# Expert vectors b2 and gamma: written to all partitions by TensorE from 16 short lines instead of two broadcast loads

**Trace summary.** The page is one execution under the profiler, slowest core; times in us unless marked ns, Lnnn a source line. Parts: engine busy times, 40 slices in busy tenths (PEclk is TensorE's granted clock), DMA queues, the critical chain, the costliest instruction groups (busy, mean ns, idle before and its releaser), DMA issues.

```text
span 814.3 us, 10700 instructions
## 1 busy us (share of the span) xinstructions
PE 707.2 (87%) x3108; PEld 404.3 (50%) x3109; DVE 480.8 (59%) x1249; ACT 275.8 (34%) x350; POOL 143.4 (18%) x135
## 2 busy tenths in 40 slices
PE   3899888887999999999995599999990799999980
PEld 2573323332445456666664366566650444666660
DVE  4219999997881222232145557777773782376876
ACT  4429888881113112121221122222220443123310
POOL 5000000000000000000000157777755700000000
PEclk9978999999999999999997589999996799999995
DMA  8500000002100000000018924333425810000102
GB/s 315 207 0 1 2 1 1 1 1 105 52 0 27 0 1 27 27 10 18 27 39 275 406 69 129 109 124 103 127 71 180 274 47 0 2 1 0 53 1 103
DMA packets 29582, 59.69 MB, mean 73 GB/s; under 512 B 3457, under 2 KB 9473, under 8 KB 29154
## 3 DMA queue, kind: packets, MB, share of 16 engines
q1 hardware_dynamic: 23410, 41.53, 14.2%
q0 software_dynamic: 4400, 14.42, 5.9%
q10 hardware_dynamic: 1728, 3.15, 1.0%
HBM read 44.67 MB, written 14.42 MB: 73 GB/s over the span
## 4 chain that ended last, share of the span: by engine, by line
PE 63%; DVE 12%; issue 10%; DVEq 7%; DMA 4%; ACT 2%; SPq 1%
PE ps L722 6%; PE ps L826 6%; DVEq L1244 5%; PE ps L887 5%; PE ps L685 5%; PE ps L708 5%; PE ps L844 5%; PE ps L901 5%; PE ps L736 4%; PE ps L735 4%; PE ps L919 3%; PE ps L918 3%; DVE counts L1248 3%; PE ps L587 3%; DMA arena<-in_ffn_gamma_dram 2%
## 5 line engine op out<-in xcount | busy, mean ns | idle before, releaser
L984 ACT ACTIVATE arena<-arena,img_bias 128x1536 f32<-128x1536 f32 x72 | 111.3, 1573 | 17.4 <-PE ps L616 16.2
L507 POOL DMA_INDIRECT work<-tokens_dram,tok x24 | 23.7, 989 | 449.3 <-DVE tok L1476 443.8
L942 ACT ACTIVATE work_r<-counts 128x1536 fp32r<-128x1536 uint16 x24 | 35.5, 1483 | 132.8 <-PE ps L736 74.9
L628 PE MATMUL ps<-arena 128*128 128x288 bf16 x384 | 65.8, 294 | 16.0 <-DVE counts L1248 15.2
L826 PE MATMUL ps<-arena,work 128*128 x248 | 64.1, 404 | 6.6 <-issue 5.1
L628 PEld LDWEIGHTS ps<-arena 128*128 128x128 bf16 x384 | 30.8, 98 | 77.8 <-DVE arena L1238 36.9
L1238 DVE TENSOR_TENSOR arena<-arena,win 128x2304 bf16<-128x2304 int16 x48 | 64.9, 1351 | 0.0
L1417 DVE SCALAR_TENSOR_TENSOR arena<-ps,arena 128x512 f32<-128x512 f32 x12 | 8.3, 691 | 95.8 <-PE ps L736 95.8
L616 PE MATMUL ps<-arena,work 128*32 128x384 f32 x576 | 62.9, 510 | 0.3 <-DVE loose L1266 0.3
L735 PE MATMUL ps<-rows_hi,work_r 128*128 128x512 f32 x144 | 61.1, 424 | 0.0
L918 PE MATMUL ps<-rows_hi,work_r 128*128 128x512 f32 x144 | 60.5, 420 | 0.0
(11 more groups left out here) (240 smaller groups left out, 1114.0 us busy)
## 6 DMA issues: line engine op xcount, KB each, us to landing
expert_rows_dram<-work SPq DMA_DIRECT2D x31, 256.0 KB, 2.0
arena<-in_x_dram SPq DMA_DIRECT2D x6, 1024.0 KB, 8.3
arena<-in_w_dram SPq DMA_DIRECT2D x1, 4096.0 KB, 19.8
tokens_dram<-arena ACTq DMA_DIRECT2D x12, 256.0 KB, 2.0
out_dram<-arena SPq DMA_DIRECT2D x3, 1024.0 KB, 4.3
arena<-in_wim_dram SPq DMA_DIRECT2D x1, 2048.0 KB, 14.7
arena<-in_wap_dram SPq DMA_DIRECT2D x1, 2048.0 KB
arena<-in_w_dram SPq DMA_DIRECT2D x1, 2048.0 KB, 8.3
```

The costliest lines, as they stand in the source:

```text
L628: last = mm(ps[:, 2 + (q // GC) % 4, 0:WW], oh_lo[pair % 4][:, a, :, c], oh_win[pair % 4][:, a, :, c], start=(q % GC == 0), stop=(q % GC = ...
L984: nc.scalar.activation(tanh_t[u][:, m, :], node_proj[:, m, :], ACT.Tanh, bias=img_bias[:, m, bass.ds(r, 1)]).then_inc(tanh_sb, 1)
```

**Old kernel.**

| | us |
|---|---|
| median of 3 runs (lowest, highest) | 815.58 (815.06, 817.87) |
| the profiled execution, and its span | 816.16, 814.3 |
| busy: TensorE matmul, VectorE, ScalarE, GpSimd | 707.2, 480.8, 275.8, 143.4 |

**Computes.**

```python
logits = xf @ router_w
gate_vals, idx = jax.lax.top_k(logits, K)
gates = jax.nn.softmax(gate_vals, axis=-1)
out = jnp.zeros_like(xf)
for e in range(E):
    h = jax.nn.relu(xf @ w1[e] + b1[e]) @ w2[e] + b2[e]
    y = _layernorm(xf + h, gamma[e], beta[e])
    w = jnp.sum(jnp.where(idx == e, gates, 0.0), axis=-1)
    out = out + w[:, None] * y
```

**Modification.** The two broadcast loads of b2 and gamma are dropped. Instead, 16 lines of 512 values (8 of b2, 8 of gamma) are loaded near the start of the program into 16 partitions beside `beta_sb` (`few_sb`). For line i, TensorE multiplies a one-hot column of the identity, broadcast to 128 columns, with the 16 lines, which puts line i on all partitions of PSUM bank 0; ScalarE copies it to its place in `spread_row`. The next line waits until that copy is done (`spread_sb`). Line 0 is placed ahead of the last route group, line 1 behind it, lines 2 to 6 behind the count matmuls, line 7 between the two slot groups, lines 8 to 10 behind them, lines 11 to 15 behind the first six beta matmuls. VectorE's first b1 now waits for b1 alone, GpSimd's first b2 for 8 lines, its first gamma for 16. `few_sb` shares a tile with `beta_sb`, and `key_i` moves into the scratch tile `work`. `evac` is the copy from PSUM on ScalarE; all operands of the new matmuls are f32.

```diff
...
+    SPREAD = (1, 2, 7, 8, 11)
...
+        spread_row = at(AH + NE * FC * D + NE * F, 2 * NE * D)
...
-        key_i = sb("key_i", [P, 48], I32)
+        key_i = work[:, 256:304].bitcast(I32)
...
-        beta_sb = sb("beta_sb", [4 * NE, D])
+        beta_few = sb("beta_few", [6 * NE, D])
+        beta_sb, few_sb = beta_few[0:4 * NE, :], beta_few[4 * NE:6 * NE, :]
...
             sp.dma_start(rw_sb[:], router.rearrange("(k p) n -> p k n", p=P)).then_inc(gnnw_in, 16)
+            sp.dma_start(few_sb[0:NE, :], b2).then_inc(few_in, 16)
+            sp.dma_start(few_sb[NE:2 * NE, :], ffn_gamma).then_inc(few_in, 16)
...
-            sp.dma_start(b1_row, b1.partition_broadcast(P)).then_inc(ffn_rows_in, 16)
+            sp.dma_start(b1_row, b1.partition_broadcast(P)).then_inc(b1_in, 16)
             sp.wait_ge(router_ps, len(GROUPS))
             for i in range(XR):
                 sp.wait_ge(xf_out[i], 16 * NB // XR)
             sp.dma_start(w1v[:, 0:w1_cut], w1d[:, 0:w1_cut]).then_inc(w1_in, 16)
-            sp.dma_start(b2_row, b2.partition_broadcast(P)).then_inc(ffn_rows_in, 16)
-            sp.dma_start(gamma_row, ffn_gamma.partition_broadcast(P)).then_inc(ffn_rows_in, 16)
...
             def scale(j):
                 e = pool.value_load(chunk_e[0:1, j:j + 1], min_val=0, max_val=NE - 1)
+                if j == 0:
+                    pool.wait_ge(spread_sb, 2 * NE)
                 pool.wait_ge(yu_ready, j + 1)
...
                 if j == 0:
-                    pool.wait_ge(ffn_rows_in, 48)
+                    pool.wait_ge(spread_sb, NE)
...
-            for b in (NB - 2, NB - 1):
-                turn_group(b, b + 1)
-                route_group(b, b + 1)
+            def spread_rows(i0, i1):
+
+                for i in range(i0, i1):
+                    if i >= 1:
+                        pe.wait_ge(spread_sb, i)
+                    mm(ps[:, 0, :], ident[4 * NE:6 * NE, 4 * NE + i:4 * NE + i + 1].to_broadcast([2 * NE, P]), few_sb, start=True,
+                       stop=True).then_inc(spread_ps, 1)
+
+            turn_group(NB - 2, NB - 1)
+            route_group(NB - 2, NB - 1)
+            turn_group(NB - 1, NB)
+            pe.wait_ge(few_in, 32)
+            pe.wait_ge(out_read, NB)
+            spread_rows(0, SPREAD[0])
+            route_group(NB - 1, NB)
+            spread_rows(SPREAD[0], SPREAD[1])
...
             last.then_inc(pos_ps, 1)
-
+            spread_rows(SPREAD[1], SPREAD[2])
 
             for k in range(TOPK):
+                if k == 1:
+                    spread_rows(SPREAD[2], SPREAD[3])
                 pe.wait_ge(slot_oh, k + 1)
...
             last.then_inc(slot_ps, 1)
-
+            spread_rows(SPREAD[3], SPREAD[4])
...
             pe.wait_ge(tok_ready, 2)
             gate_beta(0, 6)
+            spread_rows(SPREAD[4], 2 * NE)
             pe.wait_ge(w1_in, 48)
             pe.wait_ge(w2_in, 16)
...
+            def spread_out(i0, i1):
+                for i in range(i0, i1):
+                    act.wait_ge(spread_ps, i + 1)
+                    evac(spread_row[:, i * D:(i + 1) * D], ps[:, 0, :]).then_inc(spread_sb, 1)
+
             for b in (NB - 2, NB - 1):
                 norm_group(b, b + 1)
                 turned_group(b, b + 1)
+            spread_out(0, SPREAD[1])
             act.wait_ge(gate_diff, 1)
             nc.scalar.activation(gate_e[:], gate_d[:], ACT.Exp).then_inc(gate_exp, 1)
+            spread_out(SPREAD[1], SPREAD[4])
...
                 evac(gate_T[0:4 * NE, j * 512:(j + 1) * 512], ps[0:4 * NE, 6 + t % 2, :]).then_inc(tr_sb, 1)
+            spread_out(SPREAD[4], 2 * NE)
 
             tokens_out(0, 0, None)
...
-            dve.wait_ge(ffn_rows_in, 48)
+            dve.wait_ge(b1_in, 16)
             hidden_bias(0, 0, None)
...
```

More of the change, by code:

```diff
@@ L283, in gnn_moe_kernel @@
         w2_in = sem("w2_in")
-        ffn_rows_in = sem("ffn_rows_in")
+        b1_in = sem("b1_in")
+        few_in = sem("few_in")
+        spread_ps = sem("spread_ps")
+        spread_sb = sem("spread_sb")
         l1w_in = sem("l1w_in")
@@ L494, in _ @@
             pool.iota(iota_i[:], pattern=[[1, P]], base=0, channel_multiplier=0).then_inc(consts_ready, 1)
-            pool.iota(key_i[:], pattern=[[0, 3], [1, 16]], base=-32, channel_multiplier=0).then_inc(consts_ready, 1)
+            pool.iota(key_i, pattern=[[0, 3], [1, 16]], base=-32, channel_multiplier=0).then_inc(consts_ready, 1)
             pool.iota(iota_pi[:], pattern=[[1, 1]], base=0, channel_multiplier=1).then_inc(consts_ready, 1)
@@ L1208, in _ @@
             v.tensor_copy(iota_f[:], iota_i[:])
-            v.tensor_copy(first_key[:], key_i[:])
+            v.tensor_copy(first_key[:], key_i)
             v.memset(one_f[:], 1.0)
@@ L1368, in _ @@
             v.tensor_scalar(odd_i, iota_pi[:], NE.bit_length() - 1, 1, ALU.logical_shift_right, ALU.bitwise_and)
-            link(v.tensor_copy(beta_r[:], beta_sb[:]))
+            link(v.tensor_copy(beta_r[:], beta_sb))
             v.tensor_copy(odd_part[:, 0:1], odd_i)
-            link(v.tensor_tensor(beta_sb[:], beta_sb[:], beta_r[:].bitcast(F32), ALU.subtract))
+            link(v.tensor_tensor(beta_sb, beta_sb, beta_r[:].bitcast(F32), ALU.subtract))
             v.tensor_scalar(odd_part[:, 1:2], odd_part[:, 0:1], -1.0, 1.0, ALU.mult, ALU.add)
-            link(v.tensor_scalar(beta_sb[:], beta_sb[:], odd_part[0:4 * NE, 0:1], None, ALU.mult))
+            link(v.tensor_scalar(beta_sb, beta_sb, odd_part[0:4 * NE, 0:1], None, ALU.mult))
             v.scalar_tensor_tensor(out=beta_r[:], in0=beta_r[:].bitcast(F32), scalar=odd_part[0:4 * NE, 1:2],
-                                   in1=beta_sb[:], op0=ALU.mult, op1=ALU.add).then_inc(beta_ready, 1)
+                                   in1=beta_sb, op0=ALU.mult, op1=ALU.add).then_inc(beta_ready, 1)
             v.tensor_copy(iota_b, iota_f[:])
@@ L1701 @@
         'router': g['L0_ffn_router_w'], 'w1': g['L0_ffn_w1'], 'b1': g['L0_ffn_b1'].reshape(-1),
-        'w2': g['L0_ffn_w2'], 'b2': g['L0_ffn_b2'].reshape(-1),
-        'ffn_gamma': g['L0_ffn_gamma'].reshape(-1), 'ffn_beta': g['L0_ffn_beta'],
+        'w2': g['L0_ffn_w2'], 'b2': g['L0_ffn_b2'],
+        'ffn_gamma': g['L0_ffn_gamma'], 'ffn_beta': g['L0_ffn_beta'],
         'w_self': g['L1_gnn_w_self'].T, 'w_neigh': g['L1_gnn_w_neigh'].T,
```

**Estimate beforehand.** The prediction took loads to bound the stretch before, and routing plus 16 lines after: 6.7 us later, 3 us more for half-clock lines, about 1.5 us back, summed as 8 us more, giving 823.5 us, range 818 to 832.

**Effect.** The kernel now needs 2.5% more time.

| | before | after |
|---|---|---|
| median, us (4 runs each on the same chip) | 815.32 | 835.72 |
| profiled execution, its span, us | 816.16, 814.3 | 836.1, 834.2 |
| ratio after to before, 95% interval | | 1.0247 [1.0215, 1.028] |

The account below looks back on a forecast made before the run.

Parts of the forecast that it names:

- The lines become the path in place of the gamma load: Routing up to the first b1 addition: with both loads, 4 MB, gone, the chain runs through routing and the 16 lines.
- One line takes 1.9 us: Each line through one bank: 1.05 us matmul, 0.60 us copy, about 0.25 us handovers; 30 us in all.
- push the count matmuls by about 1 us: In the routing, lines 0 and 1 delay the count matmuls, which ended at 443.62 us before, by about 1 us.
- Three or four lines run at half clock: Among the 16 lines on TensorE, three or four cost 0.85 us more each, 3 us in all.
- The forecast's milestones: Expected ends in the routing: five lines at 453.3 us, three more at 460.8 us, the last five at 474.5 us.
- Turning tokens, copy and hidden matmuls take 3.0 us: First chunk, behind the last line at 474.5 us: with hidden matmuls of 1.73 us, done at 477.5 us.
- a warm TensorE gives back 1.5 us in the first chunks: First expert chunks: TensorE, warm by then, saves about 1.5 us.
- Gate turns and beta matmuls take about 5 us: Behind the three lines ending at 460.8 us: about 5 us once their inputs wait for them, ending at 465.8 us.
- It would not be slower if a line took nearer 1.4 us: With matmul and handovers nearer 1.4 than 1.9 us, lines end at about 468 us and the time is about 814.5 us.
- Before, the stretch is bound by loads: Kernel before: the chain of waits runs through the gamma load until 470.0 us, the first b1 addition right after, at 470.82.

**Why the prediction was right in direction and wrong in size.**

The main cause of the measured outcome: 16 lines stand in TensorE's program order, ahead of the routing's and the first chunk's own matmuls, each of them two f32 instructions and then a wait for a copy, and 14 of the 16 ran wholly at half clock, 2.76 us a turn where one follows another. With only lines 0 and 8 written (every chunk then uses line 0 of each table) the kernel took 815.22 us in place of 835.72. With every line kept, but alternating between two banks and contracting over 128 rows, it took 815.17 us: the waits for the copies were mostly gone, and the granted clock of the stretch from 445 to 451 us was 0.95, where it was 0.50 with the change.

The two parts can be told apart by the time from VectorE's addition of the last message block to the first b1 addition, 59.1 us with the change. The second bank alone, with the clock still at 0.50, made it 51.2 us; 128 rows on top of that, with the clock up, made it 41.0 us. A line of 128 rows at half clock takes 2.06 to 2.08 us, as a line of 16 rows does (2.07 us), so the 10.2 us of the second step came with the clock.

Point by point, in the order of the forecast, which was 823.5 us (818 to 832), 8 us slower:

- *The lines become the path in place of the gamma load.* Right: the first b1 addition moved from 470.82 to 490.82 us, it now waits for the hidden matmuls, and the matmuls of the lines hold 36.1% of the chain from 425 to 505 us.
- *One line takes 1.9 us: 1.05 us matmul, 0.60 us copy, 0.25 us handovers, one after the other.* Right for full clock: with 128 rows and one bank, two lines that ran at full clock took 1.12 us each and followed each other by 1.81 us. The first two lines were to push the count matmuls by about 1 us; they did by 1.2 us, counted from the last message block, as TensorE had other work or other waits during their copies.
- *Three or four lines run at half clock, at 0.85 us more each, 3 us in all.* This is the step that failed. 14 lines did, at 0.95 us more each (2.76 in place of 1.81). No row stood behind the count of three or four; it holds only if a TensorE that now has work is soon at full clock. In the kernel before, with TensorE busy for 15.62 of 32.00 us, the granted clock was 0.50 from 438 to 470 us. Now it was busy for 4.63 of 6.00 us from 445 to 451 us; the clock was 0.50 there, stayed at 0.50 from 451 to 470 us, and was up at 0.96 only from 473 to 476 us, behind the gate turns. The forecast's milestones, reckoned at full clock, slip accordingly: lines 2 to 6 ended at 458.4 us (453.3 forecast), lines 8 to 10 at 469.4 us (460.8), the last five at 485.0 us (474.5), the latter 10.5 us late of which 3 had been allowed.
- *Turning tokens, copy and hidden matmuls take 3.0 us, and a warm TensorE gives back 1.5 us in the first chunks.* Wrong for the same reason: they took 5.85 us, from 484.97 to 490.82 us, with the hidden matmuls at 3.77 us in place of 1.73, and the second group took 3.78 us (3.32 us before), so that nothing came back. The 1.73 us were those of the third group of the kernel before; its first group had taken 3.77 us too (the row below this list). Together with the 7.5 us beyond the allowance for the lines, 2.9 us here and the 1.5 us that did not come back make 11.9 us of the 12.2 us by which the forecast was short.
- *Gate turns and beta matmuls take about 5 us.* Right: 5.2 us, from 469.33 to 474.5 us, with line 11 among them.
- *It would not be slower if a line took nearer 1.4 us.* Wrong. With one instruction a line the turn was 1.47 us and the lines ended at 468.9 us, where 468 had been forecast, and the kernel still took 819.27 us, 1.0048 [1.0022, 1.0074] of before: turning the tokens, copy and hidden matmuls again took 5.85 us, not 3.0. The forecast of 814.5 us was also too low by its own terms: lines that end 6.5 us sooner than in 823.5 us give 817.0 us.
- *Before, the stretch is bound by loads.* True of the last wait, and not of what could be won. With both loads gone and only two lines left, the first b1 addition came 2.1 us earlier, counted from the last message block, and the third chunk's hidden matmuls at 479.99 us in place of 479.98. The trace of the kernel before has the reason: the first group of hidden matmuls, in the row below, ended at 469.90 us, and the gamma load landed at 470.02 us. Routing, gathers and the first matmuls at half clock were a second path, almost as long as the loads. There was next to nothing to pay for the lines with.

```profile
466.13 3.77 PE L826 MATMUL ps<-arena,work 128*128 x8 [0.79 <-ACT work L942]
```

The Trainium skill, "TensorE: Matmul & The Clock Gate", Part 1, says that "the default state is throttled, and activity releases the throttle". The trace agrees for the run with two banks and 128 rows (0.50, then 0.95 and 1.00). It does not for the run with two banks and 16 rows, in which TensorE was busy for 13.00 of 13.00 us at 0.50 throughout; there the measurement decides: a TensorE that the profile shows as busy was not one with a full clock.

What stays open is why the clock rose and fell where it did. With 128 rows and one bank it rose only some 24 us after the first line had begun, and fell again under line 12. With both edits it rose early, and was at 0.50 once more from 460 to 462 us, in the last group of lines. No run tells what the clock goes by; the runs show only that both edits together raised it early.

**What to carry to other kernels.**

Before a transfer is replaced by work on an engine, take the transfer away without the replacement and see how far the path moves: here, with two of the 16 lines still written, by 2.1 us of 39.7, and by 0.6 us two chunks later. Matmuls that fill gaps in a stretch where the granted clock is low are to be priced from rows at that clock, with the copy behind each, and they sit in program order ahead of whatever comes next. A forecast that a busier TensorE will warm up needs a row of the same kind of matmul at full clock.

**What the hardware showed that was not expected.**

Lines with 16 contracted rows and 512 columns, written to two banks in turn, back to back with only the two slot groups between them for 13.00 us, left the granted clock at 0.50; the same lines with 128 rows had it at 0.95 from 445 to 451 us. The 112 added rows meet zeros in the one-hot column. They cost no matmul and no column, only one fill with zeros on GpSimd near the start. Together with a second bank they took the kernel from 835.72 to 815.17 us. Each of the two alone brought much less. Counted from the addition of the last message block to the first b1 addition, the second bank brought 7.9 us (51.2 in place of 59.1 us), the 128 rows 2.7 us (56.4 us, one run), both together 18.1 us (41.0 us).
